# Writing out the loops of a Macaron layer kernel, and loading six inputs later

## The chip, the core and the metric

The kernel runs on one core of a Trainium2 chip. A core has five engines with a queue each: TensorE (matrix products and transposes), VectorE, ScalarE, GpSimd, and SyncE, which here issues nearly all transfers. Queues are worked off in order, and engines wait for each other through semaphores. The metric is the time of one execution on the device in microseconds, as a median of several.

## The reference

The input x is 8 batches of 512 tokens of 128 numbers, float32. A feed-forward layer with a token shift, then attention with three branches, then the same feed-forward layer once more:

```python
x = x + 0.5 * ffn(layernorm(x))
x = x + attn(layernorm(x))        # 16 heads; three branches, weighted by a gate
x = x + 0.5 * ffn(layernorm(x))
# attn: q from a normalised 96-wide latent;
#   a1 = causal attention with keys and values from a 32-wide latent
#   a2 = attention over the 32 tokens of highest score
#   a3 = causal attention with keys and values straight from x
#   out = (g0*a1 + g1*a2 + g2*a3) @ w_proj
# ffn:  sigmoid(xr @ Wr.T) * (relu(xk @ Wk.T)**2 @ Wv.T), xr and xk mixed with the token before
```

## The kernel before

All of x stays in on-chip memory (x_all). Batch 0 first passes a prologue: its first feed-forward layer, the norms, the latents and the choice of 32 tokens. Then come 32 iterations, one for each group of 4 heads of each of the 8 batches. An iteration has 20 steps; in each, TensorE makes scores (line 591), adds the causal mask as a last small matmul (line 596 or 599, once a step), and transposes the normalised probabilities of the step four back (line 612). VectorE takes the maxima, ScalarE the exponentials with their sums, GpSimd multiplies by the inverse sums (line 997), and VectorE and ScalarE move the transposes by turns. Between these, "extras" run at fixed steps: projections of queries (line 513, steps 9 to 11), of latent keys (line 513, step 13), values, the chosen tokens' attention, and the output. While batch b is attended to, the first layer and the latents of batch b+1 are "made" in the same iterations. After all that the last feed-forward layer runs over pairs of batches.

The order on every queue is written by hand. The two loops of interest are `Fori` loops, that is loops which the engine itself runs: one over 7 batches (a body of four iterations, from step 11 of one to step 10 of another), on each of the five queues, and one over the pairs of the last layer; SyncE has one over the eight output stores. The first 11 steps, and the last batch from step 11 on, stand outside of the loop as straight code. In a loop, the value that a wait asks for is computed in a register from the loop's variable. Two PSUM banks are used by turns for all extras; a unit's first matmul waits until the unit before the last has been read.

SyncE's queue begins the first iteration with the chosen keys' copies and a weight load, and then loads inputs 2 to 7 (input 0 and 1 were loaded in the prologue). `head` then copies the window keys into place, 12 copies of 64 KB: four when ScalarE has the unrotated part, eight when GpSimd has added up the rotated part (line 959). Step 10 of TensorE is the first to use them. VectorE, ahead of its loop, waits for all loads of inputs 1 to 7:

```python
slots(NOW0, range(CUT))
dve.wait_ge(s_xin, 16 * (B - 1))
```

Of the kernel before, what the change touches and what calls it, by code (L numbers as in the profile page):

```python
# [12 lines left out]
B, T, C = 8, 512, 128  # L13
# [72 lines left out]
def _sequence():  # L86

    seq = [(u, 0) for u in FIRST_UNITS]
    for it in range(ITERS + 1):
        for n in range(NS):  # L90
            if it == 0 and n >= CUT or 0 < it < ITERS or it == ITERS and n < CUT or it == 0:
                if it < ITERS or n < CUT:
                    for name, d in REGULAR.get(n, []):
                        if it + d < ITERS:
                            seq.append((name, it + d))
# [12 lines left out]
class Now:  # L108


    it: object
    its: int
    g: int
    batch: object = None
    made: object = None
    mades: int = -1
    s0: int = 0
# [4 lines left out]
def macaron_kernel(nc, x, wr_t, wk_t, wv_t, mu_r, mu_k, w_lat, w_gate, w_imp, g_q, g_kv,  # L122
                   wc, wq, wl, wp, ident_c, mask_c, block_c, iota_c, cosk_c, sink_c,
                   coskr_c, sinkr_c, out):
    with ExitStack() as ctx:
# [155 lines left out]
        def number(now, name, d):  # L281

            if name in BATCH_UNITS:
                return now.made, now.mades
            return now.it + d, now.its + d

        def bank_of(now, name, d=0):
            return x_bank[PLACE[name, number(now, name, d)[1]] % 2]

        def unit_done(now, name, d=0):  # L290
            return s_unit[name], number(now, name, d)[0] + 1

# [17 lines left out]
        def loop_now(b, g):  # L310

            return Now(G * b + g, g, g, b, b + 1, 1, NS * g)

        def last_now(g):
            it = ITERS - G + g
            return Now(it, it, g, B - 1, last=it == ITERS - 1)

        def after(now):

            over = now.g == G - 1  # L320
            return Now(now.it + 1, now.its + 1, (now.g + 1) % G, now.batch + 1 if over else now.batch,
                       now.made, now.mades, now.s0 + NS, last=now.made is None and now.its + 1 == ITERS - 1)

        NOW0 = Now(0, 0, 0, 0, None, -1, first=True)
        MADE0 = Now(-1, -1, G - 1, -1, 0, 0)

        @block.sync
        def _(sp):
# [88 lines left out]
            load_wcs(1)  # L417
            for b in range(2, B):
                load_x(b, s_xin)

# [56 lines left out]
        def _(pe):  # L477
            emitted = []

            def begin(now, name, d=0):  # L480

                n, ns = number(now, name, d)
                i = PLACE[name, ns]
                emitted.append((name, ns))
                if i >= 2:
                    before, k = SEQ[i - 2]
                    done, per, first = read_by[before]
                    if before in BATCH_UNITS:
                        at = (now.made if now.made is not None else B - 1) + (k - max(now.mades, 0))
                        if now.made is None:  # L490
                            at = k
                    else:
                        at = now.it + (k - now.its)
                    pe.wait_ge(done, per * at + first)
                return x_bank[i % 2]
# [264 lines left out]

            now = Now(ITERS, ITERS, 0)
            for n in range(T_LAG):
# [26 lines left out]

            with pe.Fori(0, B // 2) as i:  # L790
                ffn(pair_of(i))
            assert emitted[:len(FIRST_UNITS)] == SEQ[:len(FIRST_UNITS)]

        @block.scalar
        def _(act):
# [122 lines left out]
            slots(NOW0, range(CUT))  # L918
            with act.Fori(0, B - 1) as b:
# [9 lines left out]
            now = Now(ITERS, ITERS, 0)  # L929
            for n in range(EV_LAG):  # L930
# [14 lines left out]

            with act.Fori(0, B // 2) as i:
                ffn(pair_of(i))

        @block.gpsimd
        def _(pool):  # L950
# [11 lines left out]
            def rotate_queries(half, it):  # L962
                if half == 0:
                    if not (isinstance(it, int) and it == 0):
                        pool.wait_ge(s_qh, 16 * 3 * HG * it)
                    pool.wait_ge(s_ropeq, it + 1)
                rotate(half, rope, q_out, T, s_addq)

            def rotate_chosen(it):
                if not (isinstance(it, int) and it == 0):  # L970
# [11 lines left out]


            steps_done = pool.alloc_register("steps_done")
            pool.reg_mov(steps_done, CUT)

            def normalise_step(now, n):

                if isinstance(now.it, int):
                    pool.wait_ge(s_linv, now.it * NS + n + 1)  # L990
                else:
# [50 lines left out]
            slots(NOW0, range(CUT))  # L1042
            with pool.Fori(0, B - 1) as b:
# [9 lines left out]
            normalise_step(Now(ITERS, ITERS, 0), -1)  # L1053

# [4 lines left out]

            with pool.Fori(0, B // 2) as i:  # L1060
                ffn(pair_of(i))

        @block.vector
        def _(dve):
# [55 lines left out]
            def make(now, s):  # L1120
                c = now.made
                xb = x_all[:, bass.ds(c * T, T)]
                if s == 12:
# [181 lines left out]
            def update(now, d, batch):  # L1305
                xb = x_all[:, bass.ds(batch * T, T)]
                dve.wait_ge(*unit_done(now, "out", d))
# [83 lines left out]
            now = Now(ITERS, ITERS, 0)  # L1391
            invert_step(now, -1)
# [6 lines left out]
            def ffn_norm(pair):  # L1399
                for p, b in pair:  # L1400
                    moments(b, x_all[:, bass.ds(b * T, T)], xin[p], stats[p], mv[p], var[p], F)
                for p, b in pair:
# [4 lines left out]
            def ffn(pair, following):  # L1407
# [6 lines left out]
                if following is not None:  # L1414
                    for p, b in following:
                        moments(b, x_all[:, bass.ds(b * T, T)], xin[p], stats[p], mv[p], var[p], F)
                    for p, b in following:
# [12 lines left out]
                for p, b in pair:  # L1430
                    dve.wait_ge(F["gated"], b + 1)
                    xb = x_all[:, bass.ds(b * T, T)]
                    dve.scalar_tensor_tensor(out=xb, in0=gated[p][:], scalar=0.25, in1=xb, op0=ALU.mult,
# [5 lines left out]
            ffn_norm(first_pair)  # L1439
            with dve.Fori(0, B // 2 - 1) as i:  # L1440
                ffn(pair_of(i), pair_of(i + 1))
# [53 lines left out]
```

## Time and profile before

| | us |
|---|---|
| median of 3 runs (1657.01 to 1659.58) | 1659.06 |
| the profiled execution | 1659.59 |
| its span, first to last instruction | 1657.8 |
| TensorE busy (matmuls) | 1579.9 |
| GpSimd busy | 1328.3 |
| VectorE busy | 1233.1 |
| ScalarE busy | 965.3 |

Times in the rows are in microseconds from the span's start unless marked ns. PE is TensorE's matmuls and PEld its weight loads, DVE is VectorE, ACT ScalarE, POOL GpSimd, SPq the queue of SyncE. L591 is a line of the kernel. In a timeline, like instructions that follow each other on one engine are merged (x4), and idle time ahead of an instruction stands in brackets with what ended it; "issue" means that nothing in the profile did. PEclk is the granted TensorE clock, 1.00 for the full 2.4 GHz and 0.50 for 1.2 GHz. A table of stretches gives busy time and, in brackets, the number of instructions for PE, PEld, DVE, ACT and POOL, then clock, DMA share and GB/s.

### The profile page before, as it was taken

The page shows a single profiled execution, that of the slowest core. Times are in us where ns is not written, and L with a number is a line of the kernel's source. Part 1 is how long each engine was busy: PE and PEld are TensorE (multiplying, and loading weights), DVE is VectorE, ACT ScalarE, POOL GpSimd, SP SyncE. Part 2 cuts the span into 40 slices and gives each one's busy share as a digit, 9 for nine tenths or more (in the row PEclk, how much of TensorE's full clock was granted, in tenths as well). Part 3 has the DMA queues.
Part 4 walks back from the last instruction along what each step waited for, and adds up shares of the span by engine and source line. Part 5 has one row for each costly group of instructions (what it writes and reads, how often), then busy time and mean ns, then how long its engine had stood idle before and what let it go on. Part 6 is the DMA issues. An engine that isn't in the chain of part 4 may idle for free.

```text
span 1657.8 us, 34439 instructions
## 1 busy us (share of the span) xinstructions
PE 1579.9 (95%) x10016; PEld 1035.3 (62%) x10016; DVE 1233.1 (74%) x3425; ACT 965.3 (58%) x2922; POOL 1328.3 (80%) x1255
## 2 busy tenths in 40 slices
PE   4899999999999999999999999999999999999965
PEld 2566666666666666666666666666666666666644
DVE  4568877778777886688777787777866887677668
ACT  2366555656655665665556566556656655666634
POOL 1588888889878888888878898888888888888841
PEclk9799999999999999999999999999999999999988
DMA  2421231222222122212322222221222123222101
GB/s 70 123 53 48 57 93 51 59 59 60 78 53 65 49 75 72 59 50 54 94 50 59 59 58 79 54 65 51 73 75 56 50 53 94 59 57 62 39 1 51
DMA packets 96993, 102.27 MB, mean 62 GB/s; under 512 B 37408, under 2 KB 55072, under 8 KB 96800
## 3 DMA queue, kind: packets, MB, share of 16 engines
q1 hardware_dynamic: 95248, 98.93, 22.7%
q8 instruction: 99, 1.62, 0.4%
q10 hardware_dynamic: 1552, 0.95, 0.2%
q14 instruction: 94, 0.77, 0.2%
HBM read 27.95 MB, written 2.10 MB: 18 GB/s over the span
## 4 chain that ended last, share of the span: by engine, by line
PE 85%; DVE 8%; issue 3%; SPq 1%; ACT 1%; POOL 1%; DMA 0%; DVEq 0%; POOLq 0%; ACTq 0%
PE bank L591 31%; PE bank L612 15%; PE bank L513 11%; PE bank L623 9%; PE bank L509 6%; PE bank L596 2%; PE bank L503 2%; PE bank L707 2%; PE bank L634 2%; PE bank L645 1%; DVE negmax L1261 1%; SPq L369 1%; PE bank L539 1%; PE bank L599 1%; PE bank L647 1%
## 5 line engine op out<-in xcount | busy, mean ns | idle before, releaser
L997 POOL TENSOR_SCALAR probs<-probs,linv 128x256 f32<-128x256 f32 (+3 forms) x1024 | 1113.3, 1099 | 222.9 <-DVE linv L1284 218.3
L808 ACT ACTIVATE probs<-bank,negmax 128x256 f32<-128x256 f32 (+3 forms) x1024 | 533.7, 526 | 519.3 <-DVE negmax L1261 408.6
L591 PE MATMUL bank<-heads 96*128 96x128 f32 (+3 forms) x2048 | 671.6, 440 | 3.6 <-DMA heads<-heads 2.9
L1261 DVE TENSOR_REDUCE negmax<-bank 128x1 f32<-128x128 f32 (+2 forms) x768 | 367.1, 505 | 194.1 <-PE bank L599 103.7
L591 PEld LDWEIGHTS bank<-heads 96*128 96x128 f32 x2048 | 320.5, 192 | 162.6 <-issue 136.8
L612 PEld LDWEIGHTS bank<-ident,probs 128*128 128x128 f32 x2560 | 290.5, 141 | 164.0 <-issue 129.4
L612 PE MATMUL bank<-ident,probs 128*128 128x128 f32 x2560 | 386.8, 274 | 3.8 <-DVE probs_t L1275 1.4
L808 ACT ACTIVATION_READ_ACCUMULATOR probs<-bank,negmax 128x1 f32 x1024 | 203.6, 199 | 0.0
L1275 DVE COPY probs_t<-bank 128x512 f32<-128x512 f32 (+2 forms) x384 | 179.6, 495 | 1.7 <-PE bank L612 1.7
L823 ACT ACTIVATE probs_t<-bank 128x128 f32<-128x128 f32 (+2 forms) x384 | 159.4, 453 | 13.8 <-issue 8.1
L1256 DVE TENSOR_REDUCE negmax<-bank 128x2 f32<-128x512 f32 x128 | 87.9, 687 | 49.2 <-PE bank L596 45.6
L513 PE MATMUL bank<-nqb,wq_s 96*128 96x512 f32 x186 | 97.8, 607 | 11.2 <-issue 11.2
L596 PE MATMUL bank<-mask_b,ident_b 128*128 128x256 bf16 x384 | 105.6, 275 | 0.0
L1284 DVE RECIPROCAL linv<-lsum 128x2 f32<-128x2 f32 (+1 forms) x640 | 97.7, 153 | 2.6 <-ACT probs L808 1.6
L513 PE MATMUL bank<-xtb,wcw_s 128*128 128x512 f32 x192 | 99.3, 599 | 0.0
L957 POOL TENSOR_TENSOR heads<-heads 128x512 f32<-128x512 f32 x64 | 81.5, 1273 | 8.8 <-DVE heads L1228 8.8
L959 POOL TENSOR_TENSOR heads<-heads 128x512 f32<-128x512 f32 x64 | 87.8, 1372 | 0.0
L623 PE MATMUL bank<-probs_t,vw 128*32 128x512 f32 (+3 forms) x1024 | 75.6, 436 | 0.8 <-DVE probs_t L1275 0.8
L623 PE MATMUL bank<-probs_t,v 128*32 128x512 f32 (+3 forms) x1024 | 75.6, 436 | 0.0
L798 ACT ACTIVATE p2t<-bank 128x512 f32<-128x512 f32 x64 | 38.0, 593 | 49.7 <-PE bank L634 49.7
L599 PEld LDWEIGHTS bank<-mask_b,ident_b 128*128 128x128 bf16 x256 | 25.0, 98 | 62.5 <-issue 62.5
L596 PEld LDWEIGHTS bank<-mask_b,ident_b 128*128 128x128 bf16 x384 | 37.6, 98 | 37.4 <-issue 0.6
(206 smaller groups left out, 1858.3 us busy)
## 6 DMA issues: line engine op xcount, KB each, us to landing
heads<-heads SPq DMA_DIRECT2D x768, 64.0 KB, 2.0
wcs_s<-in_wc SPq DMA_DIRECT2D x32, 256.0 KB, 3.2
wcw_s<-in_wc SPq DMA_DIRECT2D x32, 256.0 KB, 3.2
heads<-k_out SPq DMA_DIRECT2D x128, 64.0 KB, 2.0
ksh<-s_out SPq DMA_DIRECT2D x384, 4.0 KB, 1.7
wq_s<-in_wq SPq DMA_DIRECT2D x32, 144.0 KB, 2.4
heads<-m_ck SPq DMA_DIRECT2D x32, 128.0 KB, 2.0
x_all<-in_x SPq DMA_DIRECT2D x8, 256.0 KB, 4.5
```

The source lines that it names most:

```text
L509: m = pe.matmul(o[:, n * 128:(n + 1) * 128], src[:, n * 128:(n + 1) * 128], w, start=True, stop=True)
L513: ended(pe.matmul(begin(now, name, d)[:], w, src, start=True, stop=True), name)
L591: pe.matmul(o[:, at:at + w], qh[:, h * T + qt * 128:h * T + w], (k1h, kwh)[a][:, h * T:h * T + w], start=(at == 0), stop=False)
L596: m = pe.matmul(blocks[:, ends[0]:ends[1] + 1:ends[1] - ends[0], :], ident_b[:], mask_b[:, None, :].broadcast_to([128, 2, 128]), start=Fal ...
L612: m = pe.transpose(o[:, k * 128:(k + 1) * 128], probs[:, p + k * 128:p + (k + 1) * 128], ident[:])
L623: m = pe.matmul(o_bank[32 * h:32 * h + 32, k * 128:T], v[:, k * 128 + 32 * h:k * 128 + 32 * h + 32], keys_of(a, h, k), start=False, stop=( ...
L808: m = act.activation(probs[:, p + at:p + at + w], s_bank[S_BANK[n]][:, at:at + w], ACT.Exp, bias=negmax[:, r:r + 1], accum_out=lsum[:, i:i ...
L823: m = act.activation(place(a, h, 1, qt)[:, 0], src[:, at:at + w].rearrange("p (k q) -> p k q", q=128), ACT.Copy)
L997: m = pool.tensor_scalar(cols, cols, linv[:, i + j:i + j + 1], None, ALU.mult)
L1261: m = dve.tensor_reduce(negmax[:, r:r + 1], src[:, at:at + w], axis=AX.X, op=ALU.max, negate=True)
L1275: m = dve.tensor_copy(place(a, h, 1, qt)[:, 0], src[:, at:at + w].rearrange("p (k q) -> p k q", q=128))
L1284: dve.reciprocal(linv[:, i:k], lsum[:, i:k]).then_inc(s_linv, 1)
```

## The change

The loops over batches, over the pairs of the last layer and over the output stores are written out on every engine, by Python. The loop's variable becomes a plain number, so the register that counted GpSimd's steps goes, waits ask for constants, and the two banks alternate by a unit's place in the whole sequence. On SyncE the loads of inputs 2 to 7 move from ahead of `head` of the first iteration to behind it. VectorE's wait for them stays where it is.

```diff
 @block.sync
             load_wcs(1)
-            for b in range(2, B):
-                load_x(b, s_xin)
...
             head(NOW0)
-            with sp.Fori(0, B - 1) as b:
+            for b in range(2, B):
+                load_x(b, s_xin)
+            for b in range(B - 1):
                 for g in range(G):
                     mid(loop_now(b, g))
                     head(after(loop_now(b, g)))
...
-            with sp.Fori(0, B) as b:
-                at = sp.snap(b * T)
+            for b in range(B):
                 sp.wait_ge(F["x"], b + 1)
-                sp.dma_start(out_view[:, bass.ds(b, 1)].rearrange("p o n c -> p (o n) c"),
-                             x_all[:, bass.ds(at, T)].rearrange("p (n c) -> p n c", n=NT)).then_inc(s_store, 16)
+                sp.dma_start(out_view[:, b], x_all[:, b * T:(b + 1) * T].rearrange("p (n c) -> p n c",
+                                                                                 n=NT)).then_inc(s_store, 16)
 @block.tensor
-            with pe.Fori(0, B - 1) as b:
+            for b in range(B - 1):
                 for g in range(G):
                     now = loop_now(b, g)
                     slots(now, range(CUT, NS))
                     slots(after(now), range(CUT))
...
-            with pe.Fori(0, B // 2) as i:
+            for i in range(B // 2):
                 ffn(pair_of(i))
 @block.gpsimd
-            steps_done = pool.alloc_register("steps_done")
-            pool.reg_mov(steps_done, CUT)
-
             def normalise_step(now, n):
 
-                if isinstance(now.it, int):
-                    pool.wait_ge(s_linv, now.it * NS + n + 1)
-                else:
-                    pool.wait_ge(s_linv, steps_done)
-                    pool.reg_add(steps_done, steps_done, 1)
+                pool.wait_ge(s_linv, now.it * NS + n + 1)
 @block.vector
             slots(NOW0, range(CUT))
             dve.wait_ge(s_xin, 16 * (B - 1))
-            with dve.Fori(0, B - 1) as b:
+            for b in range(B - 1):
```

TensorE, where the first iteration passes from step 10 to step 11 (steps 10 to 12 are the place of every back edge; ISA and REGISTER_ALU are register instructions). Before:

```order
L612 MATMUL bank<-ident,probs 128x128 [waits s_ev_scalar,s_norm]
L612 MATMUL bank<-ident,probs 128x128 x3
L750 UNCONDITIONAL_BRANCH
L750 ISA
L513 MATMUL bank<-nqb,wq_s 128x512 [waits s_half]
L580 ISA
L591 MATMUL bank<-heads 128x512 [waits s_exp]
L599 MATMUL bank<-mask_b,ident_b 128x128
L605 REGISTER_ALU
```

and now, with the lines' new numbers (line 501 is the helper that was at 513, 579 that of 591, 600 that of 612):

```order
L600 MATMUL bank<-ident,probs 128x128 [waits s_ev_scalar,s_norm]
L600 MATMUL bank<-ident,probs 128x128 x3
L501 MATMUL bank<-nqb,wq_s 128x512 [waits s_half]
L579 MATMUL bank<-heads 128x512 [waits s_exp]
L587 MATMUL bank<-mask_b,ident_b 128x128
L600 MATMUL bank<-ident,probs 128x128 [waits s_ev_vector,s_norm]
L600 MATMUL bank<-ident,probs 128x128 x3
L491 MATMUL bank<-ident,p 128x128 [waits s_qn,s_n2]
L491 MATMUL bank<-ident,p 128x128 x3
L579 MATMUL bank<-heads 128x256 [waits s_exp]
L579 MATMUL bank<-heads 128x256
L501 MATMUL bank<-ckb,wl_s 128x512 [waits s_ropeq,s_wl]
```

The matmuls and what they wait for are the same; the branch and the register instructions between them are gone. The last row, step 13's projection of the next latent keys, is the one that waits for VectorE's two products (s_ropeq).

SyncE, at the start of the first iteration (heads<-heads are the copies of window keys). Before:

```order
L347 DMA wcs_s<-in_wc 128x512 [waits s_unit_kv]
L330 DMA x_all<-in_x 128x4x128 x6
L369 DMA heads<-heads 32x512 [waits s_kwn]
L369 DMA heads<-heads 32x512 x3
L369 DMA heads<-heads 32x512 [waits s_addw]
L369 DMA heads<-heads 32x512 x7
L344 DMA wl_s<-in_wl 32x256 [waits s_unit_v1]
L350 DMA wcw_s<-in_wc 128x512 [waits s_unit_vw]
```

and now (364 was 369, 325 was 330):

```order
L342 DMA wcs_s<-in_wc 128x512 [waits s_unit_kv]
L364 DMA heads<-heads 32x512 [waits s_kwn]
L364 DMA heads<-heads 32x512 x3
L364 DMA heads<-heads 32x512 [waits s_addw]
L364 DMA heads<-heads 32x512 x7
L339 DMA wl_s<-in_wl 32x256 [waits s_unit_v1]
L345 DMA wcw_s<-in_wc 128x512 [waits s_unit_vw]
L325 DMA x_all<-in_x 128x4x128 x6
L364 DMA heads<-heads 32x512 [waits s_qn]
L364 DMA heads<-heads 32x512 x3
```

The six input loads stand behind the twelve copies and two weight loads, and ahead of the first copies of the next queries.

VectorE, at the same place behind step 10 of the first iteration. Before:

```order
L1284 RECIPROCAL linv<-lsum 128x2 [waits s_exp]
L1381 UNCONDITIONAL_BRANCH [waits s_xin]
L1381 ISA
L1227 TENSOR_TENSOR heads<-bank,sink 128x512 [waits s_unit_q_x2]
L1228 TENSOR_TENSOR heads<-bank,cosk 128x512
L1250 ISA
L1261 TENSOR_REDUCE negmax<-bank 128x1 [waits s_s]
```

and now:

```order
L1264 RECIPROCAL linv<-lsum 128x2 [waits s_exp]
L1207 TENSOR_TENSOR heads<-bank,sink 128x512 [waits s_unit_q_x2,s_xin]
L1208 TENSOR_TENSOR heads<-bank,cosk 128x512
L1241 TENSOR_REDUCE negmax<-bank 128x1 [waits s_s]
L1264 RECIPROCAL linv<-lsum 128x2 [waits s_exp]
L1251 COPY probs_t<-bank 128x2x2x128 [waits s_t]
L1047 TENSOR_SCALAR m_xin<-x_all 128x512
```

The wait for the seven inputs (s_xin) has not moved: it stands ahead of the two products of step 11.

## Rows read from the trace of the kernel before

**Rows 1.** Busy time by stretch: start:end, length, then busy us (count) of each engine.
```profile
290.00:484.00 194.00, 191.78 (x1242) 126.03 (x1235) 147.74 (x406) 117.46 (x360) 165.76 (x156) 0.99 0.24 63
...
1450.00:1585.00 135.00, 133.99 (x877) 87.30 (x876) 92.75 (x245) 82.80 (x262) 117.92 (x114) 1.00 0.19 49
```

**Rows 2.** TensorE's waits: what waited, for whom, total us, times, longest.
```profile
PE bank L513 <- issue: 11.2, 6, 2.0
```

**Rows 3.** Timeline of TensorE at the first back edge: start, us, line, operation, idle before.
```profile
273.93 0.28 PE L596 MATMUL bank<-mask_b,ident_b 128*128 128x256 bf16 x1
...
276.49 1.37 PE L513 MATMUL bank<-nqb,wq_s 96*128 96x512 f32 x2 [1.85 <-issue]
...
281.79 0.27 PE L596 MATMUL bank<-mask_b,ident_b 128*128 128x256 bf16 x1
```

**Rows 4.** Timeline of TensorE where the loop's last pass ends.
```profile
1431.60 0.27 PE L596 MATMUL bank<-mask_b,ident_b 128*128 128x256 bf16 x1
...
1433.87 0.28 PE L596 MATMUL bank<-mask_b,ident_b 128*128 128x256 bf16 x1
...
1437.94 0.27 PE L596 MATMUL bank<-mask_b,ident_b 128*128 128x256 bf16 x1
...
1438.49 1.02 PE L513 MATMUL bank<-ckb,wl_s 96*128 96x512 f32 x2
```

**Rows 5.** Line 750, the loop on TensorE: duration ns min/median/max, first and last start.
```profile
L750 PEldq COMPARE_BRANCH  x7: 83/3665/3792, 272.7 to 1432.6; - x7
```

**Rows 6.** Timeline of TensorE in the first iteration.
```profile
75.81 0.27 PE L596 MATMUL bank<-mask_b,ident_b 128*128 128x256 bf16 x1
...
80.28 2.05 PE L591 MATMUL bank<-heads 96*128 96x128 f32 x4 [2.90 <-DMA heads<-heads]
...
88.15 0.28 PE L596 MATMUL bank<-mask_b,ident_b 128*128 128x256 bf16 x1
```

**Rows 7.** Timeline of TensorE at the third back edge.
```profile
661.32 0.28 PE L596 MATMUL bank<-mask_b,ident_b 128*128 128x256 bf16 x1
...
668.06 0.27 PE L596 MATMUL bank<-mask_b,ident_b 128*128 128x256 bf16 x1
```

**Rows 8.** Busy time across the first and the third back edge, with the granted clock.
```profile
273.90:281.80 7.90, 6.05 (x24) 3.69 (x23) 5.43 (x13) 3.62 (x11) 3.96 (x5) 0.78 0.16 39
661.30:669.20 7.90, 5.65 (x30) 3.75 (x29) 5.72 (x16) 3.58 (x11) 4.25 (x5) 1.00 0.17 42
```

**Rows 9.** Timeline of SyncE's transfers: start, us of issuing, line, tile, count.
```profile
66.50 4.07 SPq L330 DMA_DIRECT2D x_all<-in_x  x6
70.62 8.13 SPq L369 DMA_DIRECT2D heads<-heads  x12
...
79.41 0.42 SPq L350 DMA_DIRECT2D wcw_s<-in_wc  x1
...
95.94 4.96 SPq L369 DMA_DIRECT2D heads<-heads  x8
```

**Rows 10.** Timeline of GpSimd in the first iteration.
```profile
68.54 1.26 POOL L959 TENSOR_TENSOR heads<-heads 128x512 f32<-128x512 f32 x1
```

**Rows 11.** Line 330, the input loads: duration ns, first and last start; time to landing.
```profile
L330 SPq DMA_DIRECT2D x_all<-in_x x8: 434/510/1237, 0.7 to 69.3; - x8
...
DMA to landing us min/median/max: 3.4/4.5/6.8
```

**Rows 12.** Timeline of VectorE in the first iteration.
```profile
78.87 0.69 DVE L1294 TENSOR_TENSOR p<-p,linv 128x512 f32<-128x512 f32 x1
...
85.13 0.69 DVE L1227 TENSOR_TENSOR heads<-bank,sink 128x512 f32<-128x512 f32 x1 [1.73 <-PE bank L513]
```

**Rows 13.** Timeline of VectorE at the end.
```profile
1653.89 0.68 DVE L1433 SCALAR_TENSOR_TENSOR x_all<-heads,x_all 128x512 f32<-128x512 f32 x1
```

**Rows 14.** Timeline of SyncE at the end.
```profile
1654.16 1.30 SPq L467 DMA_DIRECT2D out<-x_all  x2
```

**Rows 15.** DMA queues of the page: packets, MB, share of 16 engines.
```profile
q8 instruction: 99, 1.62, 0.4%
```

More of the change, by code:

```diff
@@ L89, in _sequence @@
     for it in range(ITERS + 1):
[L90 to L95, printed above, removed]
+        for n in range(NS if it < ITERS else CUT):
+            for name, d in REGULAR.get(n, []):
+                if 0 <= it + d < ITERS:
+                    seq.append((name, it + d))
             s = it * NS + n - CUT
@@ L108 @@
 class Now:
-    it: object
-    its: int
+    it: int
     g: int
-    batch: object = None
+    batch: int
     made: object = None
-    mades: int = -1
     s0: int = 0
@@ L283, in number @@
             if name in BATCH_UNITS:
-                return now.made, now.mades
-            return now.it + d, now.its + d
+                return now.made
+            return now.it + d
         def bank_of(now, name, d=0):
-            return x_bank[PLACE[name, number(now, name, d)[1]] % 2]
+            return x_bank[PLACE[name, number(now, name, d)] % 2]
         def unit_done(now, name, d=0):
-            return s_unit[name], number(now, name, d)[0] + 1
+            return s_unit[name], number(now, name, d) + 1
         x_view = x.rearrange("b (n p) c -> p b n c", p=128)
@@ L310, in loop_now @@
         def loop_now(b, g):
-            return Now(G * b + g, g, g, b, b + 1, 1, NS * g)
+            return Now(G * b + g, g, b, b + 1, NS * g)
         def last_now(g):
             it = ITERS - G + g
-            return Now(it, it, g, B - 1, last=it == ITERS - 1)
+            return Now(it, g, B - 1, None, NS * g, last=it == ITERS - 1)
         def after(now):
[L320 to L325, printed above, removed]
+            it = now.it + 1
+            return Now(it, it % G, it // G, now.made, now.s0 + NS, last=it == ITERS - 1)
+        NOW0 = Now(0, 0, 0, first=True)
+        MADE0 = Now(-1, G - 1, -1, 0)
         @block.sync
@@ L480, in begin @@
             def begin(now, name, d=0):
-                n, ns = number(now, name, d)
-                i = PLACE[name, ns]
-                emitted.append((name, ns))
+                n = number(now, name, d)
+                i = PLACE[name, n]
+                emitted.append((name, n))
                 if i >= 2:
@@ L487, in begin @@
                     done, per, first = read_by[before]
[L488 to L491, printed above, removed]
-                    else:
-                        at = now.it + (k - now.its)
-                    pe.wait_ge(done, per * at + first)
+                    pe.wait_ge(done, per * k + first)
                 return x_bank[i % 2]
@@ L759, in _ @@
                     slots(after(now), range(CUT))
-            now = Now(ITERS, ITERS, 0)
+            now = Now(ITERS, 0, B)
             for n in range(T_LAG):
@@ L928, in _ @@
                     slots(after(now), range(CUT))
-            now = Now(ITERS, ITERS, 0)
+            now = Now(ITERS, 0, B)
             for n in range(EV_LAG):
@@ L944, in ffn @@
                     act.activation(sig[p][:], bank[4 * p + 1][:], ACT.Tanh, scale=0.5).then_inc(F["sig"], 1)
-            with act.Fori(0, B // 2) as i:
+            for i in range(B // 2):
                 ffn(pair_of(i))
@@ L963, in rotate_queries @@
                 if half == 0:
-                    if not (isinstance(it, int) and it == 0):
+                    if it:
                         pool.wait_ge(s_qh, 16 * 3 * HG * it)
@@ L969, in rotate_chosen @@
             def rotate_chosen(it):
-                if not (isinstance(it, int) and it == 0):
+                if it:
                     pool.wait_ge(s_ksh, 16 * 3 * HG * it)
@@ L1042, in _ @@
             slots(NOW0, range(CUT))
-            with pool.Fori(0, B - 1) as b:
+            for b in range(B - 1):
                 for g in range(G):
@@ L1052, in _ @@
                     slots(after(now), range(CUT))
-            normalise_step(Now(ITERS, ITERS, 0), -1)
+            normalise_step(Now(ITERS, 0, B), -1)
             def ffn(pair):
@@ L1058, in ffn @@
                     inverse_root(rstd[p], var[p], F["rstd"])
-            with pool.Fori(0, B // 2) as i:
+            for i in range(B // 2):
                 ffn(pair_of(i))
@@ L1305, in update @@
             def update(now, d, batch):
-                xb = x_all[:, bass.ds(batch * T, T)]
+                xb = x_all[:, batch * T:(batch + 1) * T]
                 dve.wait_ge(*unit_done(now, "out", d))
@@ L1380, in _ @@
             dve.wait_ge(s_xin, 16 * (B - 1))
-            with dve.Fori(0, B - 1) as b:
+            for b in range(B - 1):
                 for g in range(G):
@@ L1390, in _ @@
                     slots(after(now), range(CUT))
-            now = Now(ITERS, ITERS, 0)
+            now = Now(ITERS, 0, B)
             invert_step(now, -1)
@@ L1400, in ffn_norm @@
                 for p, b in pair:
-                    moments(b, x_all[:, bass.ds(b * T, T)], xin[p], stats[p], mv[p], var[p], F)
+                    moments(b, x_all[:, b * T:(b + 1) * T], xin[p], stats[p], mv[p], var[p], F)
                 for p, b in pair:
@@ L1415, in ffn @@
                     for p, b in following:
-                        moments(b, x_all[:, bass.ds(b * T, T)], xin[p], stats[p], mv[p], var[p], F)
+                        moments(b, x_all[:, b * T:(b + 1) * T], xin[p], stats[p], mv[p], var[p], F)
                     for p, b in following:
@@ L1439, in _ @@
             ffn_norm(first_pair)
-            with dve.Fori(0, B // 2 - 1) as i:
+            for i in range(B // 2 - 1):
                 ffn(pair_of(i), pair_of(i + 1))
```

8 lines of the change are left out of this document (3 added, 5 removed).

## The prediction

> **What bounds the kernel now.** I read the stretches first, to see which engine fills the steady part. From 290 to 484 us TensorE is busy 191.78 of 194 us, VectorE 147.74, GpSimd 165.76; from 1450 to 1585 us it is 133.99 of 135 [rows 1]. So TensorE sets the pace, and only time in which it stands still, or runs at the lower clock, can be won. The second view is the list of TensorE's waits. One entry has nobody to blame: the matmul of line 513 stood idle 11.2 us in 6 waits, ended by "issue", which means that no semaphore held it [rows 2]. The timeline places these six at steps 10 to 12 of every fourth iteration, where the loop over batches jumps back: the transposes at 274 us end, and the next matmul starts only at 276.49 after 1.85 us of nothing, longer than usual too (1.37 for the 1.02 of a like matmul) [rows 3, 4]. The kernel has the control built in. At its seventh and last pass the branch is not taken, and TensorE runs through the same place without a gap [rows 4]. By line 750's own row its compare-and-branch took 83 ns at the least and 3665 ns in the median [rows 5]. The third view is the first iteration, where TensorE waits 2.90 us for the key copies at 80.28 us [rows 6].
>
> **The change part by part.** *1. Six back edges go.* I measure from the mask matmul of step 10 to that of step 12. Undisturbed it is 1437.94 - 1433.87 = 4.07 us [rows 4]. Across a back edge it is 281.79 - 273.93 = 7.86 us, 3.79 more [rows 3], where the granted clock averaged 0.78 over the stretch, and 668.06 - 661.32 = 6.74 us, 2.67 more [rows 7], where it stayed at 1.00 [rows 8]. There are four of the first kind and two of the second, so 4 x 3.79 + 2 x 2.67 = 20.5 us, all on TensorE's own path. What comes late next? Nothing that the rows show: at the seventh passage no other engine kept TensorE waiting either [rows 4].
>
> The Trainium skill prices this edit far lower: "Advanced Engine Details and Errata", Control Flow Timing, gives a compare-and-branch about 108 ns, which would make six of them worth 0.65 us. The row of the untaken branch (83 ns) is near that figure, the taken ones are thirty times longer, and the measurement decides. "Runtime: NRT & Kernel Launch", Instruction fetch mechanics, has a taken jump to code that is not held on chip wait until a DMA has fetched it. The 3665 ns row agrees that the taken jump waits; what for, no row here shows.
>
> *2. Register arithmetic in front of the waits.* It goes in all loops. I cost it at nothing: what hides it is TensorE's queue of running matmuls. The stretch inside the loop is busy to 98.9%, the written-out one to 99.3%, and a step takes the same time in both but for the six seams [rows 1]. If that cover were gone, the price would be bounded by the difference, 0.4% of some 1350 us, 5 us; below, by nothing.
>
> *3. The six loads' move, first iteration.* Here one stall goes and another comes. Now: six input loads are issued at 66.50, taking 4.07 us, and the twelve key copies wait behind them until 70.62, taking 8.13 us [rows 9]. TensorE, idle from 77.4 on, starts at 80.28, 1.53 us after the last copy's issue ended (70.62 + 8.13 = 78.75), and runs slow for a while. From the mask of step 9 (75.81) to that of step 12 (88.15) is 12.34 us [rows 6]; undisturbed it is 1437.94 - 1431.60 = 6.34 [rows 4]. The stall thus costs 6.0 us: 2.90 of waiting and 3.1 of clock.
>
> With the change the first four copies take the loads' place at 66.50 and end by 69.0, half of the 4.96 us in which eight such copies are issued elsewhere [rows 9]; the other eight must wait for GpSimd's addition, which ends at 69.80 [rows 10], and so end at 74.8. By the same 1.53 us the keys are there at 76.3, before TensorE asks at 77.4. That stall goes, with 1 us to spare.
>
> Two weight loads follow, from 78.75 to 79.83, 1.1 us [rows 9], so the six inputs are issued from 75.9 on. Before, the last of them was issued at 69.3 and landed up to 6.8 us later [rows 11], so at 76.1, 9.6 us after the first issue. Again there is a weight load just ahead and copies right behind, so I take the same 9.6: 85.5 us. VectorE waits there, behind step 10, for all seven loads, though only input 1, loaded in the prologue, is used next. It finishes its earlier work at 79.56 [rows 12] and has one maximum left, so it stands for some 5 us. Queued behind that wait are the two products of lines 1227 and 1228, 0.69 us each and overlapping a little [rows 12], 1.3 us; TensorE's key projection waits for them, since it takes over their bank. TensorE gets there at 75.81 + (1438.49 - 1431.60) = 82.7 [rows 4, 6] and can go on at 85.5 + 1.3, with the handing over 86.9. Now it starts this projection at 88.15 + 0.55 = 88.7. So the change is 1.8 us ahead there, and has just stood for 4.2 us. The clock after it costs 1.9 us if it is as after the 1.85 us of a back edge (3.79 - 1.85) and 3.1 if as after the 2.90 us of the first stall; I take 2.4. Net: 0.6 us lost. Bounds: if the last input landed 4.5 us after its issue, the median [rows 11], all would be there 2.3 us earlier, and with no loss of clock that is a gain of 4.1; 1.5 us later, if its issue is held up as long as the longest of these issues lasted (1237 ns) and a little more, with 3.1 us of clock, is a loss of 2.8. The outer bound is a gain of 6.0, if the new wait cost nothing.
>
> *4. The end.* The second output of the last pair is ready at 1653.89 + 0.68 = 1654.57, and its store is issued at 1654.16 + 1.30 - 0.38 = 1655.08, since the queue's own loop does register work and a branch between two stores [rows 13, 14]. Written out it can go at about 1654.6: 0.5 us gained, on the last link of the chain. The three edges of the last layer's own loops lie between 83 ns and 1.85 us each [rows 3, 5]. I take the lower end and cost them at nothing, since these bodies are short and an engine at its edge waits for another there; uncovered, at the upper end, they would be worth 5.6 us.
>
> Sum against the profiled execution (1659.59 us, span 1657.8 and 1.8 around it): 1659.59 - 20.5 + 0.6 - 0.5 = 1639.2. The median of the runs shown, 1659.06, lies 0.5 lower, so I forecast 1638.7 us.
>
> **The rivals.** *A. The input wait is hidden.* Then the first iteration gives back its 6.0 us: 1659.06 - 20.5 - 6.0 - 0.5 = 1632.1. For it: only the first of the loads is pressing, and none of the others is read before the second pass of the loop. Against it: VectorE's wait counts all seven, and the last input is not even issued before 79 us. Half of it (inputs early, no loss of clock) gives 1635.
>
> *B. The input wait spreads.* VectorE, 5 us behind, has its own backlog (moments of the next batch, maxima), ScalarE and GpSimd queue behind it, and GpSimd, busy for 85% of the loop [rows 1], makes it up slowly. Another 4 us of TensorE idling: 1643. Against it: before, VectorE came to line 1227 at 85.13 as well [rows 12], and TensorE was held up no more after it.
>
> *C. Straight code is fetched late: slower.* TensorE's program is now streamed in one go; if its blocks came late as the loop's target does, each would cost 2.67 us [rows 7]. The larger instruction queue moved 99 packets [rows 15]; if all came late that is 264 us, 1900 in all; the change is slower from the eighth late block on (20.5 / 2.67). For it: a fetch of that kind is what is seen at the edges. Against it: the passes of the loop also stream most of their code, and the written-out last batch ran from 1450 to 1585 at 99.3% [rows 1].
>
> *D. The gap is not the branch's.* If something else at this place holds TensorE (the first matmul's operands, a neighbour's own edge), the six gaps stay and the result is 1659.06 - 0.5 + 0.6 = 1659.2, the same. By the branch time of the Trainium skill's page "Advanced Engine Details and Errata" (Control Flow Timing) it would come out about here. Against it: the seventh passage, which differs in the branch alone.
>
> **How the numbers follow.** Forecast 75% (1636.5 to 1641.5 as its own range); A, with its half, 10%; B 8%; C 4%; D 3%. The runs shown lie within 1.3 us of each other's middle, and about 0.2%, 3.3 us, is what a measurement of this kernel can tell from no change. The range runs from 1634.0, which takes in the half of A, to 1643.5, which takes in B. Faster: all but C and D and a little more for what I don't see, 92%; same 4%; slower 4%.
>
> **What would show it.** In the changed kernel's profile the "issue" entry of that matmul should vanish from TensorE's waits, and step 10 to step 12 should take 4.07 us at every fourth iteration. In the first iteration the key wait at step 10 should be gone, VectorE should stand until about 85.5 us for the inputs, and TensorE's key projection should start near 86.9 and run slow at first. The last store should be issued 0.03 us after its data instead of 0.5. I am wrong if gaps appear in the middle of straight code, if a batch still takes 193 to 194 us from seam to seam instead of 190, or if step 13 of the first iteration starts before 84 or after 89 us.

## The result, and the profile after

The changed kernel takes 1645.89 us in the median of four runs (1643.35 to 1647.15), the kernel before 1659.32 beside it: a ratio of 0.992, with an interval of 0.9903 to 0.9937. So 13.4 us are gained where 20.4 were forecast, and the time lies above the range. The direction was right, the gain was forecast half as large again as it is. The profiled execution took 1645.02 us, its span 1643.2.

TensorE in the steady part, in the table of stretches, which answers to [rows 1]:

```profile
290.00:484.00 194.00, 193.67 (x1253) 126.94 (x1253) 151.42 (x420) 118.99 (x364) 168.81 (x159) 1.00 0.24 64
```

It is busy 193.67 of 194 us, against 191.78, at full clock. The "issue" entry of [rows 2] is gone. Among TensorE's waits one entry is new, and one has grown, from 1.2 us in 3 waits to 2.7 in 9 (line 501 is 513 of before, 600 is 612, 811 is 823):

```profile
PE bank L501 <- DVE heads L1208: 4.0, 1, 4.0
...
PE bank L600 <- ACT probs_t L811: 2.7, 9, 0.7
```

The first is the key projection of the first iteration. The timelines of TensorE, VectorE and SyncE there:

```profile
81.58 0.27 PE L584 MATMUL bank<-mask_b,ident_b 128*128 128x256 bf16 x1
...
86.27 2.04 PE L501 MATMUL bank<-ckb,wl_s 96*128 96x512 f32 x2 [3.97 <-DVE heads L1208]
```
```profile
84.83 0.69 DVE L1207 TENSOR_TENSOR heads<-bank,sink 128x512 f32<-128x512 f32 x1 [5.11 <-DMA x_all<-in_x]
```
```profile
66.13 8.09 SPq L364 DMA_DIRECT2D heads<-heads  x12
...
75.35 3.38 SPq L325 DMA_DIRECT2D x_all<-in_x  x6
```

The key copies no longer hold TensorE [rows 6]: steps 10 and 11 take 2.28 and 2.27 us between mask matmuls. VectorE stands until 84.83 for the inputs, and TensorE goes on at 86.27, at half speed at first (2.04 us for what takes 1.02).

The second is a small wait that comes back at every seam between batches. TensorE and ScalarE at the first seam:

```profile
274.44 0.27 PE L584 MATMUL bank<-mask_b,ident_b 128*128 128x256 bf16 x1
...
278.50 0.27 PE L584 MATMUL bank<-mask_b,ident_b 128*128 128x256 bf16 x1
...
282.67 0.63 PE L600 MATMUL bank<-ident,probs 128*128 128x128 f32 x4 [0.25 <-ACT probs_t L811]
```
```profile
281.48 0.47 ACT L796 ACTIVATE probs<-bank,negmax 128x256 f32<-128x256 f32 x1
...
281.93 0.59 ACT L811 ACTIVATE probs_t<-bank 128x512 f32<-128x512 f32 x1
```

The back edge is gone: from the mask of step 10 (274.44) to that of step 12 (278.50) are 4.06 us. But the transposes of step 14 wait for a move that ScalarE makes only after an exponential.

With all six seams added up, and pitches taken between mask matmuls, the two spans differ like this:

| part of the span | before to after, us | forecast |
|---|---|---|
| prologue, to the first mask matmul | -0.57 | 0 |
| first iteration, steps 10 to 19 | +1.03 | +0.6 |
| six seams, steps 11 and 12 | -20.45 | -20.5 |
| six seams, steps 13, 15 and 19 | +3.36 | 0 |
| other steps of the loop | +0.4 | 0 |
| from the last mask matmul to the end | +1.67 | -0.5 |
| span | -14.57 | -20.4 |

So two entries are to be explained: what took 3.4 us at the seams, and the last part. A third question is whether the two that look right are so for the reason given.

### The profile page after: what moved, and what is told of

It is laid out like the page before. It is cut to its first block, busy times and chain, and to the rows that moved or that the text cites. A ratio compares the mean times of both kernels' runs of the same rounds, so it can differ in the third digit from the quotient of the medians.

```text
span 1643.2 us, 31351 instructions
## 1 busy us (share of the span) xinstructions
PE 1575.7 (96%) x10016; PEld 1031.0 (63%) x10016; DVE 1235.8 (75%) x3425; ACT 966.2 (59%) x2922; POOL 1333.5 (81%) x1255
## 4 chain that ended last, share of the span: by engine, by line
PE 81%; DVE 14%; ACT 1%; POOL 1%; issue 1%; DMA 1%; SPq 0%; DVEq 0%; ACTq 0%; POOLq 0%
PE bank L579 29%; PE bank L600 14%; PE bank L501 9%; PE bank L611 9%; PE bank L497 6%; PE bank L584 2%; DVE negmax L1241 2%; PE bank L695 2%; PE bank L622 2%; PE bank L491 1%; PE bank L633 1%; DVE probs_t L1255 1%; DVE negmax L1236 1%; POOL probs L977 1%; PE bank L527 1%
```

## The experiments

The tables below use one measure for a seam: how much longer its steps take, between mask matmuls, than the same steps of the last batch (4.07 us for steps 11 and 12; 2.27, 2.28 and 1.37 for steps 13, 15 and 19), summed over six seams.

### The edges one at a time

TensorE's batch loop alone is written out, in the kernel before:

```diff
-            with pe.Fori(0, B - 1) as b:
+            for b in range(B - 1):
```

> The kernel before with TensorE's loop over batches alone written out; the other four engines keep theirs, and the loads stay where they were. Theory (the gap belongs to TensorE's own jump back): all six gaps go, 20.4 us, less some 0.6 a batch that VectorE's late moments take instead, so 16 to 20 us under before, 1639 to 1643, and steps 10 to 12 take 4.1 us at every seam. Rival (another engine's own edge, or operands, hold TensorE there): the gaps stay and the time is 1659.

Measured: 1653.99 us, a ratio of 0.9975 (0.9963 to 0.9986), 4 us gained and not 16 to 20. Neither theory: the gaps at step 11 do go, and others open two and four steps on. Timelines of VectorE, ScalarE and TensorE at the first seam:

```profile
273.00 0.69 DVE L1227 TENSOR_TENSOR heads<-bank,sink 128x512 f32<-128x512 f32 x1 [2.00 <-issue]
```
```profile
273.77 0.60 ACT L823 ACTIVATE probs_t<-bank 128x512 f32<-128x512 f32 x1 [1.79 <-issue]
```
```profile
274.51 0.63 PE L612 MATMUL bank<-ident,probs 128*128 128x128 f32 x4 [1.39 <-ACT probs_t L823]
...
279.14 0.63 PE L612 MATMUL bank<-ident,probs 128*128 128x128 f32 x4 [0.80 <-ACT probs_t L823]
```

VectorE and ScalarE each stand 1.8 to 2.0 us for nothing at their own back edge, and TensorE now waits for both. The reverse is the kernel before with the other four loops written out, and TensorE's kept (one of four like edits is shown):

```diff
-            with sp.Fori(0, B - 1) as b:
+            for b in range(B - 1):
# and so for act, pool and dve
```

> The kernel before with the batch loops of the other four engines written out, TensorE's kept. Theory: TensorE's six gaps stay at 2.7 to 3.8 us over the undisturbed time and the time stays within 2 us of before, 1657 to 1660. Rival (the gaps belong to another engine's edge): up to 20 us gained.

Measured: 1654.97 us (0.998, 0.9969 to 0.9991). That is a little lower than expected, and its trace does not show why (the profiled execution, 1660.47 us, was the longest of the ten); TensorE's gaps stay, as its list of waits shows:

```profile
PE bank L513 <- issue: 11.1, 6, 2.0
```

The two gains, 4 and 3 us, do not add up to what both together bring. So the edges lie on top of each other. Which of them matter, two pairs should tell:

```diff
# TensorE and ScalarE
-            with pe.Fori(0, B - 1) as b:
-            with act.Fori(0, B - 1) as b:
+            for b in range(B - 1):
# TensorE and VectorE
-            with pe.Fori(0, B - 1) as b:
-            with dve.Fori(0, B - 1) as b:
+            for b in range(B - 1):
```

> The kernel before with the batch loops of TensorE and ScalarE written out, VectorE's, GpSimd's and SyncE's kept. With TensorE's alone written out, step 13 took 1.55 us too long at every seam, since ScalarE's move came late by ScalarE's own edge (1.79 us of issue), and step 15 took 1.04 too long. Theory (each engine's edge is a wait of its own, and they covered each other): step 13 goes back to 2.27, VectorE's edge (2.00 us of issue) stays and keeps step 15 over 3 us; some 9 us faster than with TensorE's alone, 1644 to 1647. Rival (VectorE's edge is behind both): step 13 stays at 3.8 and the time at 1654.

> The kernel before with the batch loops of TensorE and VectorE written out, ScalarE's, GpSimd's and SyncE's kept. Theory: ScalarE's edge stays, so step 13 stays at some 3.8 us at every seam; step 15, where the exponentials wait for maxima, falls from 3.3 to 2.7 at the most, as in the kernel with all loops written out; some 4 us faster than with TensorE's alone, 1649 to 1651. Rival (VectorE's edge is behind both): step 13 back to 2.27 and 1643 to 1645.

Measured: 1655.38 us for the first (0.9986, 0.9972 to 0.9999), 1645.15 for the second (0.994, 0.9918 to 0.9963). Step 13 of the first takes 3.3 to 3.6 us, so neither of its theories holds: ScalarE's edge is gone, and VectorE's reaches TensorE by a second path, the bank of the key projection. Timelines of VectorE and TensorE in the kernel with TensorE and ScalarE written out:

```profile
278.54 0.69 DVE L1227 TENSOR_TENSOR heads<-bank,sink 128x512 f32<-128x512 f32 x1 [2.00 <-issue]
```
```profile
279.98 1.10 PE L513 MATMUL bank<-ckb,wl_s 96*128 96x512 f32 x2 [0.87 <-DVE heads L1228]
```

In the second pair ScalarE's edge remains, as expected (step 13 takes 3.6 to 3.9 us). Step 15 is undisturbed: TensorE comes some 1.5 us later there, and at the first seam VectorE is through its work on the next batch at 275.92, just ahead of step 13's mask (275.99); in the changed kernel it is so 1.4 us behind that mask (282.19 and 280.77). I had left that step at 2.7, and so the time some 4 us too high. ScalarE's timeline and TensorE's wait for it:

```profile
273.06 0.60 ACT L823 ACTIVATE probs_t<-bank 128x512 f32<-128x512 f32 x1 [1.68 <-issue]
```
```profile
PE bank L612 <- ACT probs_t L823: 8.8, 9, 1.5
```

All three, with GpSimd's and SyncE's loops kept:

> The kernel before with the batch loops of TensorE, ScalarE and VectorE written out; GpSimd's and SyncE's kept, and the loads ahead of the key copies as before. Theory (only these three edges hold TensorE; each covered the others): steps 11 and 13 at every seam are undisturbed, step 15 at 2.7 and step 19 at 1.55 for VectorE's late moments, as where all five loops are written out; the six seams cost 3.7 us together and the time is 1641 to 1644. Rival (GpSimd's or SyncE's edge is next in the row): a new wait of 0.5 us or more at every seam, 1646 or more.

Measured: 1638.44 us (0.9891, 0.9874 to 0.9908), better than expected, with the seams as the theory has them. TensorE's wait for ScalarE's move:

```profile
PE bank L612 <- ACT probs_t L823: 2.3, 9, 0.7
```

The edges of GpSimd and SyncE cost nothing that can be seen. The sums over six seams, in us:

| batch loops written out | steps 11, 12 | 13 | 15, 19 | sum |
|---|---|---|---|---|
| none (before) | 20.4 | 0 | 0.4 | 20.9 |
| all but TensorE's | 19.9 | 0 | 0.0 | 19.9 |
| TensorE | 0 | 9.2 | 7.5 | 16.7 |
| TensorE, ScalarE | 0 | 6.7 | 10.0 | 16.7 |
| TensorE, VectorE | 0 | 8.8 | 0 | 8.8 |
| TensorE, ScalarE, VectorE | 0 | 0 | 4.0 | 4.0 |
| all (after) | 0 | 0 | 3.8 | 3.8 |

### What is left at the seams

VectorE normalises the next batch (its "moments" and variance) at steps 12 and 13 of a batch's first iteration. If that makes its maxima late, and through the exponentials ScalarE's move, then the last 3.8 us go when this work is done earlier. (In VectorE's code s counts the steps from the first iteration of a batch on; 83 and 84 are nine steps ahead of the next batch's 12 and 13.)

```diff
-                if s == 12:
-                    moments(c, xb, m_xin, m_stats, m_mv, m_var, S1)
-                if s == 13:
-                    variance(c, m_stats, m_mv, m_var, S1)
+                if s == 12 and c < 2 or s == 83 and 0 < c < B - 1:
+                    k = c + (s == 83)
+                    moments(k, x_all[:, k * T:(k + 1) * T], m_xin, m_stats, m_mv, m_var, S1)
+                if s == 13 and c < 2 or s == 84 and 0 < c < B - 1:
+                    variance(c + (s == 84), m_stats, m_mv, m_var, S1)
```

> The changed kernel with the moments and the variance of the batch to be made moved ahead, from steps 12 and 13 of the first iteration of a batch to steps 3 and 4 of that same iteration, for batches 2 to 7. Theory (VectorE's moments delay the maxima, these the exponentials, these ScalarE's move for which the transposes wait): step 15 falls from 2.72 to 2.28 and step 19 from 1.56 to 1.4 in six of seven batches, 3.4 us gained, about 1642.5. If the wait only moves with the work, to steps 5 to 10, the time stays at 1646. Rival: the 0.6 us per batch come from something else at this place (the order of the banks, instructions fetched late); then steps 15 and 19 stay as they are and the time too.

Measured: 1642.08 us (0.9899, 0.9883 to 0.9916), about 3 us under the changed kernel. Steps 15 and 19 take 2.28 and 1.37 at all six seams, and no other step of the loop became longer. The place of 282.67 above, in this kernel's timeline of TensorE:

```profile
280.50 0.27 PE L584 MATMUL bank<-mask_b,ident_b 128*128 128x256 bf16 x1
280.61 0.60 PE L600 MATMUL bank<-ident,probs 128*128 128x128 f32 x4
281.05 1.02 PE L695 MATMUL bank<-p2t,vbd 128*128 128x512 f32 x2
```

The transposes start 0.11 us after the mask, with no wait. The theory holds.

### The loads of inputs 2 to 7

The loads back ahead of the key copies, with all loops written out:

```diff
+            for b in range(2, B):
+                load_x(b, s_xin)
             ...
             head(NOW0)
-            for b in range(2, B):
-                load_x(b, s_xin)
```

> The changed kernel with the loads of inputs 2 to 7 back ahead of the first key copies: the written-out loops alone. If the first iteration's books are as read in the two traces (the old stall of 6.0 us at step 10 came back, the new wait for inputs went), step 10 there takes 6.3 us again, step 13 2.3 instead of 8.2, and the time is about 1.0 us under the changed kernel's, some 1645. If the move of the loads has a price that does not show in the first iteration (a later transfer pushed back), it gains 2 us or more. Steps 15 and 19 of each batch's first iteration keep their 0.6 us over the old time by the theory that VectorE's moments are late there whatever the loads do.

And the reverse, the kernel before with the loads moved alone:

> The kernel before with only the loads of inputs 2 to 7 moved behind the first key copies; all loops kept. By the books of the first iteration (6.0 us of the old stall gained, 7.0 us of the new wait lost) it is 1.0 us slower than before, about 1660; the prediction had 0.6 slower. If the loops' register work and the input wait add up, more than 2 us slower. The time of the tail is that of before (2.4 us for the weighted values of the last layer at 1640) if the tail's fall of the clock belongs to the written-out loops, 3.8 us if not.

Measured: 1642.83 us (0.9903, 0.9887 to 0.992) without the move, some 2.6 us under the two sets of the changed kernel (0.992 and, run again, 0.9918); and 1660.84 (1.0017, 1.0006 to 1.0028), some 2.5 us over the median of before beside it (2.8 by the ratio), with it. The first iteration was expected right in kind, but the old stall is smaller than in the trace of before. TensorE's timeline in the kernel with the loads ahead:

```profile
79.16 1.95 PE L579 MATMUL bank<-heads 96*128 96x128 f32 x4 [1.83 <-DMA heads<-heads]
```

It waits 1.83 us instead of 2.90 [rows 6], and steps 10 and 11 lose 3.7 us instead of 6.0. In the kernels with the loads ahead of the copies these two steps lose 6.0 (before), 6.3, 5.9, 3.7, 2.9, 2.4, 1.9 and 1.6 us, 3.9 in the mean. With the loads behind, steps 13 and 14 lose 7.0 (after), 7.2, 6.9 and 6.8. So the move costs 3.1 us in the mean. The first figure varies for two reasons. The wait itself is 1.4 to 3.3 us, and the clock behind it differs. The kernel with TensorE's loop written out waits longer than the one above, in TensorE's list of waits:

```profile
PE bank L591 <- DMA heads<-heads: 2.6, 1, 2.6
```

It loses 2.9 us by it, hardly more than the wait. The table of stretches over some 12 us from step 9's mask on has the clock, with before first and its repeat (a wait of 1.7 us, a loss of 1.9) second:

```profile
76.00:88.20 12.20, 9.30 (x34) 5.51 (x33) 7.20 (x18) 5.07 (x18) 6.28 (x7) 0.72 0.31 82
```
```profile
75.50:88.00 12.50, 10.80 (x58) 6.98 (x57) 11.08 (x36) 7.85 (x25) 10.00 (x10) 1.00 0.28 71
```

The stall of before is followed by a lower clock, that of its repeat by none.

The new wait is for all inputs, though only input 1 is due. With a semaphore of its own for that one:

```diff
-            load_x(1, s_xin)
+            load_x(1, s_x1)
             ...
+                    if c == 2:
+                        dve.wait_ge(s_xin, 16 * (B - 2))     # ahead of batch 2's moments
             ...
-            dve.wait_ge(s_xin, 16 * (B - 1))
+            dve.wait_ge(s_x1, 16)
```

> The changed kernel with input 1 on a semaphore of its own: VectorE waits for that alone ahead of the loop, and for inputs 2 to 7 only where batch 2's moments are made, a batch later. Theory: the 5.1 us of VectorE's standing and the slow restart behind it are all that the first iteration lost, so step 13 there falls from 8.2 to 2.3 and step 14 from 2.4 to 1.4, 7.0 us gained, about 1639. Rival: GpSimd or the key copies hold TensorE at the same place anyway; then step 13 stays over 5 us and the gain is under 3 us.

Measured: 1638.57 us (0.9879, 0.9863 to 0.9896), 6 to 7 us under the changed kernel. Step 13 takes 2.27 and step 14 1.37; of the 7.0 us so gained 0.6 are lost again at steps 15 and 19 of the same iteration, as at the seams. The key projection in TensorE's timeline:

```profile
82.16 0.27 PE L584 MATMUL bank<-mask_b,ident_b 128*128 128x256 bf16 x1
82.27 0.60 PE L600 MATMUL bank<-ident,probs 128*128 128x128 f32 x4
82.70 1.02 PE L501 MATMUL bank<-ckb,wl_s 96*128 96x512 f32 x2
```

It starts 0.54 us after the mask, with no wait, where the changed kernel has 4.69 (86.27 - 81.58). With the earlier moments as well:

> The two edits together: wait for input 1 alone ahead of the loop, and moments of batches 2 to 7 nine steps earlier. If both gains are there and independent, 7.0 + 3.4 us under the changed kernel, about 1635.5. If they share a cause (VectorE's backlog), the sum is smaller than the two gains apart.

Measured: 1637.01 us (0.9871, 0.9854 to 0.9887), the fastest of all, 21 us under before. The wait for the inputs and those at the seams are gone, and the last mask matmul comes 4.0 us sooner than with the semaphore alone (1559.20 and 1563.16 us). The median shows 1.6 of these, since the stretch behind that matmul took 75.7 us in this kernel's trace and 74.3 in the other's. That stretch is the next question.

### The two kernels once more

> The changed kernel once more, unaltered, to see which of its differences return. Steps 15 and 19 of the first iteration of a batch and the wait for inputs should return to 0.1 us. If the fall of TensorE's clock 66 us ahead of the end (the weighted values in 3.8 us instead of 2.4) is chance, it can be missing here and the profiled time is then 1.4 us lower, 1643.6; if it belongs to the change, it is there again at the same place.

> The kernel before once more, unaltered, for a second look at what one trace of it cannot tell: how long the clock stays at half after each stall, and the tail from the last mask matmul to the end, 72.6 us in the one trace and 74 to 76 in all others so far. If those 72.6 belong to the kernel before (its last layer's loops, its stores), they return within 0.3 us; if they are what the clock happened to do, some 75.

Measured: 1644.8 us for the changed kernel (0.9918, 0.9895 to 0.9941) and 1656.68 for the kernel before (1.0005, 0.9993 to 1.0016). Seams and input wait of the changed kernel returned, step 13 with 7.7 us instead of 8.2. The last stretch did not return in either. The table of stretches from the last mask matmul to the end, for before, before again, after and after again:

```profile
1585.22:1657.80 72.58, 40.28 (x238) 29.00 (x236) 53.84 (x181) 27.59 (x50) 14.06 (x14) 0.85 0.10 29
```
```profile
1578.90:1654.30 75.40, 45.67 (x238) 31.75 (x236) 53.93 (x181) 27.61 (x50) 14.04 (x14) 0.76 0.10 28
```
```profile
1568.99:1643.20 74.21, 41.95 (x238) 29.57 (x236) 53.88 (x181) 27.61 (x50) 14.08 (x14) 0.83 0.10 29
```
```profile
1568.19:1643.60 75.41, 45.25 (x238) 31.52 (x236) 53.97 (x181) 27.61 (x50) 14.06 (x14) 0.76 0.10 29
```

Same instructions on every engine; length and clock (0.85, 0.76, 0.83, 0.76) go together. TensorE waits much in this stretch, and its clock falls here and there, not at the same places in all of these executions. Over eight traces with the last layer's loops kept the stretch takes 74.7 us in the mean (72.6 to 76.1), over six with them written out 75.1 (74.2 to 75.7). Writing these loops out neither gains nor costs anything that can be seen. All but 0.2 of the +1.67 in the first table, which the stores take (below), lies within what this stretch varies by with its clock.

The seams of before are not fixed either. In the second trace steps 11 and 12 lose 15.8 us over the six seams, 1.8 to 2.2 at four of them and 3.8 to 4.0 at two, and steps 13, 15 and 19 lose 2.9: 18.7 in all instead of 20.9. Over steps 11 and 12 the granted clock averaged 1.00 at the four and 0.78 to 0.79 at the two, where the first trace had 0.78 to 0.79 at four.

## Why the prediction was wrong

**Step 1, the six edges, failed.** The steps 11 and 12 did become 4.07 us long, and the "issue" entry went, as predicted. What failed is the answer to what comes late next, "nothing that the rows show". With all loops written out VectorE comes late next: its work on the next batch, at steps 12 and 13, holds TensorE at steps 15 and 19 and costs 3.8 us over six seams (0.4 before), which go when it is done earlier. The term came out at 17.1 us in the traces (20.9 to 3.8); by the medians of the two kernels that leave the loads alone, 1642.83 and 1638.44, each against before beside it, it is 15 to 18. It was also sized on a trace that had a lower clock after four of the six edges; the second trace of before has 18.7 where the first has 20.9.

"All on TensorE's own path" was wrong as well, though it costs this sum nothing, since the change takes all loops. TensorE's jump alone makes nearly the whole gap (19.9 us with the other loops written out). But taking it alone gains only 4 us by the medians (20.9 or 18.7 to 16.7 in the traces), since VectorE's and ScalarE's jumps happen at the same time and hid under it.

The control was not one. I took the seventh passage as "differing in the branch alone". There the branches of ScalarE and VectorE are not taken either, and there is no next batch to be made, so VectorE has no moments at step 12. The passage shows that TensorE can run through if nobody is late, not that nobody is. What would have told it stood in the trace of before. ScalarE's wait list, VectorE's timeline at the first edge, and the branches' own rows (ScalarE's and VectorE's loop, durations in ns):

```profile
ACT probs_t L823 <- issue: 8.1, 4, 2.2
```
```profile
278.18 0.69 DVE L1227 TENSOR_TENSOR heads<-bank,sink 128x512 f32<-128x512 f32 x1 [2.03 <-PE bank L513]
```
```profile
L919 ACTq COMPARE_BRANCH  x7: 40/45/54, 276.2 to 1436.1; - x7
```
```profile
L1381 DVEq COMPARE_BRANCH  x7: 55/63/63, 275.0 to 1434.9; - x7
```

ScalarE already stood for nothing at four edges. VectorE's pause of 2.03 us is put down to TensorE, which came last; its own jump, 2.00 us as the later runs show, lies in the same pause. And the branch rows of these two show 45 and 63 ns, with the whole of the standing behind them, so looking for a long branch finds only TensorE's [rows 5]. The Trainium skill's "Runtime: NRT & Kernel Launch" (Instruction fetch mechanics) has a taken jump to code that is not held on the chip wait for that code. The waits after the taken jumps on three engines (1.85 us on TensorE [rows 3], 2.00 and 1.79 above) agree that the jump is what costs, and no run here shows what is waited for.

**Step 2, register arithmetic, held.** Where only the three engines' loops are written out, GpSimd's and SyncE's registers stay, and nothing is lost by it; and where TensorE's loop alone is kept, the steps away from the seams take together what they take in the changed kernel.

**Step 3, the loads, was right in its mechanism.** VectorE goes on at 84.83 us (forecast 85.5), TensorE at 86.27 (86.9) after standing 3.97 (4.2), both earlier by the prologue's 0.57, and the net is 1.03 (0.6). The term was mis-sized all the same: the 6.0 us of the old stall came from one trace in which the clock fell after it. The mean of eight is 3.9, and the move costs some 2.5 to 2.8 us by the whole kernels' times, about at the bound of 2.8 that stood there.

**Step 4, the end, failed.** VectorE's last result, SyncE's last two stores, and the landing of all (min/median/max):

```profile
1639.10 0.69 DVE L1412 SCALAR_TENSOR_TENSOR x_all<-heads,x_all 128x512 f32<-128x512 f32 x1
```
```profile
1639.21 1.09 SPq L461 DMA_DIRECT2D out<-x_all  x2
```
```profile
DMA to landing us min/median/max: 2.3/2.6/2.9
```

The last store does go out early, at 1639.21 + 1.09 - 0.37 = 1639.93, 0.14 us after its data. But it is now issued 0.72 us behind the other store instead of 0.92, and the two land 2.6 and 2.9 us after their issue, where they took 2.3 to 2.4 before. From the data to the last landing 3.02 us pass instead of 2.83: the earlier issue is lost again, inside a stretch that varies by more. That the stores slow each other by being closer is likely, but no run takes it apart.

Rival D, "the gap is not the branch's", had 3%. Half of it was true: with TensorE's branch alone gone, most of the gap moves two steps on. Rival A is excluded by the first iteration, C by the straight code, in which no gap of its kind is seen; B's spreading was not seen: step 14 of the first iteration takes 1.07 us longer by the clock, step 15 is undisturbed. Against the sum of 1639.2 for the profiled execution, the 5.8 us are 3.4 at the seams, 2.2 at the end (mostly what the clock did there) and 0.4 in the first iteration, with 0.2 less for prologue and other steps.

## What to carry to other kernels

A gap that several engines have at the same time belongs to all of them: before it is credited to the engine on the path, look for standing without a releaser on its neighbours at the same microseconds, and ask of each what it would wait for if the first gap were gone, and what it has to do there besides. A passage serves as a control only if the neighbours do there what they do elsewhere. And a stall's price has two parts, the wait and what the clock does after it; the second differs from execution to execution, so a single trace gives no fixed figure for it.

## What was not expected of the hardware

- With TensorE's loop written out, a taken back edge has VectorE stand 2.0 to 2.2 us and ScalarE 1.6 to 1.9 us, while their branch rows show 63 and 45 ns. On TensorE the branch row itself is long (3665 ns in the median).
- A longer wait is not always the one with the lower clock behind it: TensorE's wait for the key copies of 1.83 us cost 3.7 us in one kernel, one of 2.6 us cost 2.9 in another. In the second trace of the unchanged kernel steps 11 and 12 of a seam lost between 1.8 and 4.0 us.
- The last two stores, of 256 KB, landed 2.6 and 2.9 us after their issue when issued 0.72 us apart, and 2.3 to 2.4 when issued 0.92 apart.
